# Perceiver-style block on one core: the ending with its second layer moved, activations by quarters, and sixteen unread products

**Profile.** One profiled execution on the slowest core, in us unless ns is written; L12 is line 12 of the kernel. 1 busy time (PEld: TensorE's weight loads), 2 busy tenths in 40 slices (PEclk: granted clock), 3 DMA queues, 4 the chain that ended last, 5 costly groups with the idle time before them and its releaser, 6 DMA issues.

```text
span 744.6 us, 18455 instructions
## 1 busy us (share of the span) xinstructions
PE 712.0 (96%) x7368; PEld 576.3 (77%) x7368; DVE 405.6 (54%) x1086; ACT 324.9 (44%) x697; POOL 202.9 (27%) x160
## 2 busy tenths in 40 slices
PE   4999999999999999999999999999998999999965
PEld 1789888888888888888888888877766766776632
DVE  4833333333754444544532333368479888888775
ACT  3525456455434444444444444454324433443432
POOL 2610001001977547547530000002022213212110
PEclk9999999999999999999999999999999999999998
DMA  7241333332231231231121111716001101101200
GB/s 254 93 174 66 114 121 115 117 120 88 58 125 57 88 120 32 88 120 32 32 64 32 40 55 32 257 33 238 1 1 29 43 1 42 42 14 29 44 15 28
DMA packets 46631, 56.81 MB, mean 76 GB/s; under 512 B 15088, under 2 KB 35824, under 8 KB 45328
## 3 DMA queue, kind: packets, MB, share of 16 engines
q1 hardware_dynamic: 41840, 39.20, 17.2%
q0 software_dynamic: 3328, 16.78, 6.3%
q10 hardware_dynamic: 1440, 0.53, 0.3%
HBM read 51.19 MB, written 2.16 MB: 72 GB/s over the span
## 4 chain that ended last, share of the span: by engine, by line
PE 81%; DVE 11%; issue 3%; DMA 2%; ACT 2%; SPq 0%; DVEq 0%; POOL 0%; ACTq 0%
PE bank L229 65%; PE bank L434 4%; PE bank L592 3%; PE bank L448 3%; PE bank L425 3%; DVE s_sb L1346 2%; DMA stage<-in_w_xq 2%; DVE y_sb L1323 1%; PE bank L555 1%; DVE h_max L1353 1%; DMA stage<-in_w_xo 1%; DVE X L1406 1%; DVE h_sb L1330 1%; DVE y_quant L1313 1%; PE bank L614 0%
## 5 line engine op out<-in xcount | busy, mean ns | idle before, releaser
L229 PE MATMUL bank<-ctx_high,wk_high 128*128 128x258 f32 x512 | 147.3, 288 | 0.1
L229 PE MATMUL bank<-ctx_low,wk_high 128*128 128x258 f32 x512 | 144.6, 282 | 0.0
L229 PE MATMUL bank<-ctx_high,wk_low 128*128 128x258 f32 x512 | 144.1, 281 | 0.0
L229 PEld LDWEIGHTS bank<-ctx_high,wk_high 128*128 128x128 f32 x512 | 96.8, 189 | 13.7 <-issue 13.3
L229 PE MATMUL bank<-wv_high,ctx_high 128*128 128x512 f32 x256 | 105.9, 414 | 0.0
L764 ACT ACTIVATE vals<-bank 128x512 f32<-128x512 f32 x64 | 38.2, 597 | 144.4 <-PE bank L229 144.4
L229 PE MATMUL bank<-wv_low,ctx_high 128*128 128x512 f32 x256 | 101.2, 395 | 0.0
L229 PE MATMUL bank<-wv_high,ctx_low 128*128 128x512 f32 x256 | 100.9, 394 | 0.0
L229 PEld LDWEIGHTS bank<-ctx_low,wk_high 128*128 128x128 f32 x512 | 96.7, 189 | 0.0
L229 PEld LDWEIGHTS bank<-ctx_high,wk_low 128*128 128x128 f32 x512 | 96.5, 188 | 0.0
L754 ACT ACTIVATE kT<-bank,bxk 128x257 f32<-128x257 f32 x128 | 60.0, 470 | 57.4 <-PE bank L229 57.1
(11 more groups left out here) (208 smaller groups left out, 1361.1 us busy)
## 6 DMA issues: line engine op xcount, KB each, us to landing
raw<-in_ctx_t SPq DMA_DIRECT2D x32, 514.0 KB, 3.9
stage<-in_w POOLq DMA_DIRECT2D x16, 1024.0 KB, 5.9
X<-in_x SPq DMA_DIRECT2D x4, 512.0 KB, 4.3
v_last<-last_values SPq DMA_DIRECT2D x32, 64.0 KB
out<-X SPq DMA_DIRECT2D x8, 256.0 KB, 2.4
stage<-in_w_xv SPq DMA_DIRECT2D x1, 1024.0 KB, 9.0
stage<-in_w_xq SPq DMA_DIRECT2D x1, 1024.0 KB, 11.7
stage<-in_w_xk SPq DMA_DIRECT2D x1, 1024.0 KB, 5.6
```

The lines of the kernel that those rows point to most:

```text
L229: last = pe.matmul(to, left(i, c), right(j, c), start=(c == 0 and i + j == 0), stop=(c == C - 1 and i == 1))
```

**Old kernel.**

| | us |
|---|---|
| median of 3 runs (lowest, highest) | 746.77 (746.16, 748.95) |
| the profiled execution's own time | 746.6 |
| its span in the trace | 744.6 |
| mean granted TensorE clock | 0.993 |
| PE busy, share of the span | 712.0, 96% |
| DVE, ACT, POOL busy | 405.6, 324.9, 202.9 |

**Reference program.**

```
x = x + cross_attention(layernorm(x), context)        # 16 heads, 257 context rows, mask
x = x + retention(layernorm(x))                       # scores * decay, layernorm, gate by swish, W_o
x = x + ffn(layernorm(x))                             # two "bitlinear" layers, gelu between
bitlinear(x, W, b): ternary W (scale mean|W|); x rounded to -128..127 by its row's largest magnitude; product; scales; + b
```

**Change tried.** In the steady part two things change: `quantise_tokens` makes the scale `y_quant[:, 3:4]` behind `yq` and not ahead of it, and waits for it at its end; `round_hidden` waits for the third step of `scale_hidden` and not for the fourth.

In the ending PE's order becomes: six products of `feed_down(T - 3)`, `project_gated(T - 1)`, the last two of `feed_down(T - 3)`, sixteen products of 128x512 into bank 3 that nobody reads, `turn_quantised(T - 1)`, first half of block T-2 turned, first quarter of the first layer of T-1, second half of T-2 turned, the other three quarters, all 16 second-layer products of T-2, and then block T-1 by quarters of 512 columns. ACT takes `gated_high` one gelu earlier. DVE takes `quantise_tokens(T - 1)` ahead of both `limit_hidden` of T-2 and of `add_forward(T - 3)`. For the last block DVE rounds the first quarter and ACT the other three; DVE limits all four; DVE copies turned quarters 0 and 3, ACT 1 and 2.

```diff
@@ PE
+            def turn_hidden_half(t, half):
+                pe.wait_ge(h_ready, 2 * t + 1 + half)
...
+                    last = pe.transpose(bank_b[1 - half][:, c * P:(c + 1) * P], hq[:, f * P:(f + 1) * P], idb[:, :])
+            def keep_running(count):
+                for _ in range(count):
+                    pe.matmul(bank[3][:, :], yqT[:, 0, :], w1q[:, 0, 0:512], start=True, stop=True)
+            def turn_quarter(n):
+                pe.wait_ge(quarter_ready, n + 1)
...
+            def feed_down_quarter(n):
+                pe.wait_ge(*((quarter_copied, 1), (quarter_kept, 1), (quarter_kept, 2), (quarter_copied, 2))[n])
...
             turn_gated(T - 1)
-            feed_down(T - 3, range(FC // 2, FC))
+            feed_down(T - 3, range(FC // 2, FC - 2))
             project_gated(T - 1, 0, False)
-            turn_hidden(T - 2)
-            feed_down(T - 2, range(FC // 2), 2)
+            feed_down(T - 3, range(FC - 2, FC))
+            pe.wait_ge(h_biased, 4 * (T - 1))
+            keep_running(16)
             turn_quantised(T - 1)
-            pe.wait_ge(h_biased, 4 * (T - 1))
-            pe.wait_ge(hT_kept, 2)
-            feed_up(T - 1, range(4))
-            feed_down(T - 2, range(FC // 2, FC), 2)
-            turn_hidden(T - 1)
+            turn_hidden_half(T - 2, 0)
+            feed_up(T - 1, (0,))
+            turn_hidden_half(T - 2, 1)
+            feed_up(T - 1, (1, 2, 3))
+            feed_down(T - 2, range(FC), 2)
+            turn_quarter(0)
+            turn_quarter(1)
+            turn_quarter(2)
             pe.wait_ge(out_ready, T - 2)
-            feed_down(T - 1)
+            feed_down_quarter(0)
+            turn_quarter(3)
+            for n in range(1, 4):
+                feed_down_quarter(n)
@@ ACT
-                act.wait_ge(h_step, 4 * t + 4)
+                act.wait_ge(h_step, 4 * t + 3)
...
             activate_hidden(T - 2, 1)
+            gated_high(T - 1)
             activate_hidden(T - 2, 2)
-            gated_high(T - 1)
             activate_hidden(T - 2, 3)
             round_hidden(T - 2, 0, last_quant)
             round_hidden(T - 2, 1, last_quant)
-            keep_hidden(T - 2, 0)
-            keep_hidden(T - 2, 1)
             keep_quantised(T - 1)
-            for n in range(4):
+            keep_hidden(0)
+            activate_hidden(T - 1, 0)
+            keep_hidden(1)
+            for n in range(1, 4):
                 activate_hidden(T - 1, n)
-            round_hidden(T - 1, 1, h_quant)
-            keep_hidden(T - 1, 0)
+            for n in range(1, 4):
+                round_quarter(n)
+            act.wait_ge(ffn_projected, T - 1)
+            keep_quarter(1)
+            keep_quarter(2)
@@ DVE, quantise_tokens
-                dve.tensor_scalar(y_quant[:, 3:4], y_quant[:, 1:2], w_scale[:, 0:1], 1.0 / QB, ALU.mult, ALU.mult).then_inc(y_step, 1)
-                dve.wait_ge(y_step, 5 * t + 4)
+                dve.wait_ge(y_step, 5 * t + 3)
                 dve.tensor_scalar(y_quant[:, 2:3], y_quant[:, 0:1], y_norm[3][:, 0:1], QB, ALU.mult, ALU.mult).then_inc(y_step, 1)
-                dve.wait_ge(y_step, 5 * t + 5)
+                dve.wait_ge(y_step, 5 * t + 4)
                 dve.tensor_scalar(y_sb[:, :], y_sb[:, :], y_quant[:, 2:3], ROUND, ALU.mult, ALU.add).then_inc(y_rounded, 1)
                 dve.wait_ge(y_rounded, t + 1)
                 dve.tensor_scalar(yq[:, :], y_sb[:, :], ROUND, QB, ALU.subtract, ALU.min).then_inc(y_ready, 1)
+                dve.tensor_scalar(y_quant[:, 3:4], y_quant[:, 1:2], w_scale[:, 0:1], 1.0 / QB, ALU.mult, ALU.mult).then_inc(y_step, 1)
+                dve.wait_ge(y_step, 5 * t + 5)
@@ DVE, ending
-            add_forward(T - 3)
             add_retained(T - 1, 0)
             measure_normed(T - 1)
+            quantise_tokens(T - 1)
             limit_hidden(T - 2, 0)
             limit_hidden(T - 2, 1)
-            quantise_tokens(T - 1)
+            add_forward(T - 3)
...
-            first = h_sb[:, 0:FF // 2]
+            first = h_sb[:, 0:512]
             dve.tensor_scalar(first, first, h_quant[:, 2:3], ROUND, ALU.mult, ALU.add).then_inc(h_rounded_first, 1)
-            limit_hidden(T - 1, 0, (h_rounded_first, 1))
-            limit_hidden(T - 1, 1, (h_rounded, 2 * (T - 1) + 1))
-            dve.wait_ge(h_turned, 4)
-            dve.tensor_copy(hqT[:, FC // 2:FC, :], bank_b[6][:, :].rearrange("p (c n) -> p c n", n=P)).then_inc(hT_kept_late, 1)
+            dve.wait_ge(h_turned, 2)
+            limit_quarter(0)
+            limit_quarter(1)
+            limit_quarter(2)
+            dve.wait_ge(ffn_projected, T - 1)
+            copy_quarter(0)
+            limit_quarter(3)
+            copy_quarter(3)
             add_forward(T - 2, scales=last_quant, place=2)
             add_forward(T - 1)
```

More of the change, by code:

```diff
@@ L161, in build_block @@
         bank = [stack.enter_context(nc.psum_tensor(f"bank{i}", [P, 512], F32)) for i in range(8)]
-        bank_b = {i: bank[i][:, :].bitcast(BF16) for i in (0, 5, 6)}
+        bank_b = {i: bank[i][:, :].bitcast(BF16) for i in (0, 1, 5, 6)}
         x_landed, ident_landed, small_landed = (
@@ L205, in build_block @@
         h_step, h_rounded, h_ready = sem("h_step"), sem("h_rounded"), sem("h_ready")
-        h_measured, h_rounded_first, hT_kept_late = sem("h_measured"), sem("h_rounded_first"), sem("hT_kept_late")
+        h_measured, h_rounded_first, h_rounded_rest = sem("h_measured"), sem("h_rounded_first"), sem("h_rounded_rest")
+        quarter_ready, quarter_turned = sem("quarter_ready"), sem("quarter_turned")
+        quarter_kept, quarter_copied = sem("quarter_kept"), sem("quarter_copied")
         h_turned, hT_kept, hT_landed = sem("h_turned"), sem("hT_kept"), [sem("hT0_landed"), sem("hT1_landed")]
@@ L259, in build_block @@
         UP_BANK = (5, 6, 3, 4)
+        H_BANK = (5, 6, 0, 1)
         TURNED = T - 2
@@ L594, in feed_up @@
                     last.then_inc(hidden, 1)
[L596 to L602, removed]
+            def turn_hidden_half(t, half):
+                pe.wait_ge(h_ready, 2 * t + 1 + half)
+                for c in range(FC // 2):
+                    f = half * FC // 2 + c
+                    last = pe.transpose(bank_b[1 - half][:, c * P:(c + 1) * P], hq[:, f * P:(f + 1) * P], idb[:, :])
+                last.then_inc(h_turned, 1)
+            def keep_running(count):
[3 more added lines that the diff above has]
+                pe.wait_ge(quarter_ready, n + 1)
+                for c in range(C):
+                    f = n * C + c
+                    last = pe.transpose(bank_b[H_BANK[n]][:, c * P:(c + 1) * P], hq[:, f * P:(f + 1) * P], idb[:, :])
+                last.then_inc(quarter_turned, 1)
+            def feed_down_quarter(n):
+                pe.wait_ge(*((quarter_copied, 1), (quarter_kept, 1), (quarter_kept, 2), (quarter_copied, 2))[n])
+                for f in range(n * C, (n + 1) * C):
+                    last = pe.matmul(bank[7][:, :], hqT[:, f, :], w2q[:, f, :], start=(f == 0), stop=(f == FC - 1))
+                if n == 3:
+                    last.then_inc(ffn_projected, 1)
             def feed_down(t, chunks=range(FC), to=7):
@@ L607, in feed_down @@
                         if isinstance(t, int) and t >= TURNED:
[L608 to L611, removed]
+                            pe.wait_ge(hT_kept, 1 + f // (FC // 2))
                         else:
@@ L866, in gated_high, with keep_hidden @@
                                scale=0.5).then_inc(gT_high, 1)
-            def keep_hidden(t, half):
-                act.wait_ge(h_turned, 2 * (t - TURNED) + half + 1)
+            def keep_hidden(half):
+                act.wait_ge(h_turned, half + 1)
                 act.activation(hqT[:, half * FC // 2:(half + 1) * FC // 2, :],
-                               bank_b[5 + half][:, :].rearrange("p (c n) -> p c n", n=P), ACT.Copy).then_inc(hT_kept, 1)
+                               bank_b[1 - half][:, :].rearrange("p (c n) -> p c n", n=P), ACT.Copy).then_inc(hT_kept, 1)
             def keep_quantised(t):
@@ L930, in _, with round_quarter, keep_quarter @@
             tail(T - 1, more=False)
+            def round_quarter(n):
+                act.wait_ge(h_step, 4 * T - 1)
+                part = h_sb[:, n * 512:(n + 1) * 512]
+                act.activation(part, part, ACT.Identity, bias=rounding[:, :], scale=h_quant[:, 2:3]).then_inc(h_rounded_rest, 1)
+            def keep_quarter(n):
+                act.wait_ge(quarter_turned, n + 1)
+                act.activation(hqT[:, n * C:(n + 1) * C, :], bank_b[H_BANK[n]][:, 0:D].rearrange("p (c n) -> p c n", n=P),
+                               ACT.Copy).then_inc(quarter_kept, 1)
             activate_hidden(T - 2, 0)
             activate_hidden(T - 2, 1)
+            gated_high(T - 1)
             activate_hidden(T - 2, 2)
-            gated_high(T - 1)
             activate_hidden(T - 2, 3)
@@ L1318, in quantise_tokens @@
```

(27 more changed lines are left out.)

**Outcome.** New time over old: 0.9933, so faster.

The changed kernel takes 741.91 us (median of 6 runs, 741.27 to 743.47) against 747.30 for the kernel before (6 runs, 746.16 to 748.95): a ratio of 0.9933 over all runs (the two medians alone give 0.9928), 95% interval 0.9922 to 0.9944. That is 0.67% less, beyond the 0.5% that counts, with 742.5 forecast. The profiled execution took 741.27, its span is 739.5.

A forecast was written before the change was run, and what follows sets the result against it. PE taken as saturated until the last two slices, bound by its waits (`y_sb` in steady blocks) and a low-clock ending; 746.6 - 5.5 + 1.26 = 742.4, with 0.17 to the median 742.5 us, range 739.0 to 745.2 (own range 741.6 to 743.6).

The forecast's parts named there:

- The ending: Everything behind the last steady block: 2.45 up to rounding, 1.57 to the first product, 1.5 in the products, 5.5 us earlier.
- the turned half: First half of T-2 turned ahead of the first quarter of T-1's first layer; claimed to cost 0.2 us there.
- The last products: Last block's 16 products at the upper clock, with quarter 3's turning: 3.85 against 5.35 us, 1.5 saved.
- the limits moved: Ending, up to `yq`: without both `limit_hidden` between, and with the moved scale step, 1.15 us saved.
- The gate's order: Ending: gate turned ahead of a gelu, `gT_low` and `project_gated` about 0.45 earlier; with the delayed add, `y_moments` 1.1 us earlier.
- The steady blocks: Small scale step behind `yq` delays gate and scores: 0.23 in five blocks, 0.11 in the last `tail`, 1.26 us lost.
- its end is set by POOL; to begin 0.12 earlier gains nothing: Steady blocks: `y_sb` ends 0.30 behind POOL's add, so starting it earlier saves nothing against the added small step.
- a sign of being wrong: Steady blocks: L1323 (`y_sb`) at 0.5 us would show the forecast wrong; about 1.6 us would show it right.
- the rival in which DVE goes first: Shared ports, steady blocks: `y_sb` ends 1 us earlier, PE's `retain` wait goes, 3.0 us gained, 739.5 us; chance 0.22.
- The clock before the last block: Rival: PE's idle stretch before the last block's quarters drops the clock, costing 1.7 us, 744.2 us; chance 0.22.
- The slower rival: Ending: unread products do not hold the clock, which stays low to the end, 8.8 us more, 751 us; chance 0.05.
- Its point of decision: The slower rival decides if granted clock is 0.5 from 719 on and does not return within the first layer.

The follow-up runs named there:

- steady_only: The kernel before with only the two steady edits (scale's step behind `yq`, rounding one step earlier): 747.92 us against 747.57, ratio 1.0.
- limits_first: The changed kernel with both limits of T-2 ahead of `quantise_tokens(T - 1)` on DVE again: 743.60 us, ratio 0.9942 to the kernel before.
- limits_held: limits_first with 23 unread products, seven more, ahead of turning `yq`: 743.41 us, ratio 0.9944 to the kernel before.
- halves: The changed kernel with the last block rounded, turned and copied in halves as before: 744.65 us, ratio 0.9962 to the kernel before.
- halves_held: halves with eight more unread products in the idle stretch ahead of turning: 742.95 us, ratio 0.9943 to the kernel before.
- look_again: The changed kernel, unaltered, measured a second time for its spread: 742.65 us at a granted clock of 1.00.
- gap_filled: The changed kernel with six more unread products ahead of turning the first quarter of the last block: 742.64 us, ratio 0.9939 to the kernel before.
- look_third: The changed kernel, unaltered, measured a third time for its spread: 744.95 us at a granted clock of 0.995.

**Why the prediction was right, and where it was not.**

**The ending: 5.5 predicted, 5.54 measured.** The traces stand 0.44 us apart at the last `retain` (703.53, 703.97), and that is added to what the numbers above show as earlier. `y_moments` came 1.16 earlier (717.98 to 717.26; taken 1.1). `yq` ended 2.35 earlier (722.37 to 720.46; 2.25). The biases ended 2.66 earlier (728.90 to 726.68; 2.46): 0.10 of the difference is that of `yq`, and the first product followed `yq` 1.36 later where I had 1.27 and 0.20 for the turned half. Rounding began 2.67 earlier (732.00 to 729.77). From there to the first product of the last block 2.35 passed instead of 3.77: 1.42 gained where I had 1.57, with quarters limited in 0.43 and copied in 0.42 each. The last products gained 5.45 - 3.93 = 1.52 (1.5). The sum is 5.61, and the last add with its store took 0.07 longer.

That each term lies within 0.2 of its forecast is in part luck, since they rest on one trace of the kernel before. Against steady_only, whose ending is the old one but for the scale's step, the biases would end 3.95 earlier behind the last `retain` and the last products gain 0.82. What the two traces agree on is the whole: 5.54 and 5.78.

The runs price three parts of the change one by one: the unread products 1.60, quarters 0.89 with the clock held either way, the limits moved 0.87 with the clock held. The unread products have no term of their own in the sum, which took the upper level for granted. For the limits I had expected 1.0 (limits_first) and 1.2 (limits_held), for the quarters 1.2 (halves) and 1.0 (halves_held). The gate's order and the turned half were not tried by themselves.

**The steady blocks: 1.26 of loss predicted, 0.50 measured.** The failing step is "its end is set by POOL; to begin 0.12 earlier gains nothing". `y_sb` with a lead of 0.16 over POOL's add (0.09 to 0.16 in the five blocks) went first and took 0.49; with the lead of 0.05 before it had not. The prediction had named `y_sb` at 0.5 us as a sign of being wrong, and it came. The Trainium skill's rule (page "SBUF — State Buffer", section "SBUF: two separate sides") is that the one that starts first has the shared ports for its whole instruction. The trace of the changed kernel agrees with that, and the row at 0.05 still does not. But the rival in which DVE goes first, with 3 us of gain, did not come either: it took the stall for gone, while `yq`, the next instruction, then ran into POOL's add. A start earlier by 0.12 only exchanged which of the two waits. What remained of the loss is 0.05 to 0.10 in each of five blocks and 0.12 in the last `tail` (24.46 to 24.58 between the last two `retain`), the value that I had for it (0.11).

**Rivals.** The clock before the last block: priced 1.7, found in one trace of the changed kernel at 1.63, and not in its two others. The two middle runs of the six had mean clocks of 1.00 and 0.999, against 0.995 in the trace with both falls, so I take it for a part of the spread and not of the median; those runs left no trace. The slower rival (no hold, low to the end) did not come. Its point of decision was the clock in the first layer, which read 1.00; and without the products, the clock came back within that layer.

**The forecast of 742.5** was 0.6 above the measured median, and part of that closeness is luck: the kernel before had a median of 747.30 over all its runs instead of 746.77, which would have put the forecast 0.5 higher. By the profiled executions I forecast 4.24 us of gain (746.6 to 742.36) and 5.33 came (to 741.27). Of the 1.09 between them the mis-sized term of the steady blocks has 0.76; the profiled execution's time outside its span, which fell from 2.0 to 1.77 for a reason that no run shows, has 0.23; the stretch ahead of the first `retain` and the ending have 0.1. The prediction's own range of 741.6 to 743.6 is narrower than its bounds: taken in full, those of the last block and of the steady blocks give 740.8 to 744.0.

**What to carry to other kernels.**

When one instruction runs long behind another engine's, look at the instruction behind it before you count the stall as won or as lasting: move the other engine's work out of both, as waiting for `yq` did here for 2.4 us. Where a last serial stage has idle time for TensorE, price the next products at both clock levels, and fill the idle time with products that nobody reads; here sixteen were worth 1.6 us. And cut the span at an instruction that repeats: an effect of 0.5 us that no median of runs could show repeated within 0.1 us between traces. That holds while the clock is the same; where it falls, compare more than one trace before you trust the parts.

**What was not expected of the hardware.**

The same idle time on TensorE of 1.51 us ahead of the quarters lost the clock in one trace of the changed kernel and kept it in two, and in the traces of five other kernels with the same stretch it was kept as well; 2.00 and 2.04 us lost it in the one trace each that had them there. Near the start, 2.04 us ahead of the products at 20 us kept the clock in look_again, and 2.10 (gap_filled) and 2.21 (look_third) lost it. So at 1.51 and at 2.04 us both outcomes came about; the length of an idle stretch alone did not tell them apart, and the last products should be planned for both levels. What decides was not found.

At the start, the first trace of the changed kernel and look_again differ by 1.2 us in the load of the weights, 27.42 against 28.62 at the first run of 144 products, with the clock at 1.00 in both. What delays the load was not tried.
